# Attention with layer norm and a binary dense branch on one core: a duo's block of weighing behind its first maximum in place of its second

## Chip, cores and metric

The kernel runs on one core of a Trainium2 chip. The metric is the device time of one execution in microseconds (us); the program has a single core, so its time is that core's.

## What is computed

The input is 16 batches of 1024 rows of 256 values. Each row is normalised (mean and variance over the 256). The normalised rows go through an attention layer with 16 heads of 16 values, against 1024 keys and values that all batches share, and through a dense layer whose weights are only signs. The result is the sum of both, the normalised rows and the input. Cut to what matters:

```python
xn = layernorm(x)                              # x: (16, 1024, 256)
q = relu(xn @ Wq.T + bq); k = relu(keys @ Wk.T + bk); v = relu(values @ Wv.T + bv)
score = einsum('bhsd,bhtd->bhst', heads(q), heads(k)) / sqrt(16)
a = einsum('bhst,bhtd->bhsd', softmax(score, axis=-1), heads(v))
attn = transpose(a, (0, 1, 3, 2)).reshape(q.shape) + xn
w = (weights >= 0) * 2 - 1
x + attn + clip((xn @ w.T) * scale + bias, -100, 100)
```

## The kernel before

A batch is done in two half-steps of 8 heads each, so there are 32 of them, and each half-step has three kinds of work in flight: the exponentials and the weighing of one half (named `att` in the code), the row maxima of the next half, and the end of the half before (`last`). The softmax needs, for each row of queries, the maximum of its scores. So the scores are multiplied twice: once with queries as rows, for the maxima, and once with keys as rows, with the maxima's negative in three extra rows of the stack (51 rows of the array in place of 48), for the exponentials.

**Duos.** A half-step is a loop over 32 duos (`DUOS`). In one duo TensorE issues, in order:

- `scores` (line 440) for two units, called a and b here. A unit is two matmuls of 128x512, one for each side: side 0 stands on rows 0 to 63 of the array, side 1 on rows 64 to 127. The unit's tile of 128x1024 in PSUM (`score_ps`, two tiles) goes to ScalarE, which writes the exponentials (line 591) to `probs`.
- between the two units, in some duos, a job (`do_job`): a dense product (lines 514, 516), a projection of queries (lines 499 to 503) or a turn of normalised rows (line 491). The first half-step of a batch has jobs in duos 1, 3, 5, 7, 10 and 12 (four dense, two projections), the second in duos 1, 3, 6 and 9 (two turns, two projections). A job takes one of the two `score_ps` tiles, so b goes to the tile that a had, and waits until a's exponential is done.
- four `maxima` (line 471), m0 to m3: one matmul each, 48 rows by 128x512. Sides alternate, m0 and m2 on side 0, m1 and m3 on side 1. Each fills one bank of a ring of three (`RING`), and VectorE reduces each bank to one column of maxima (line 679). A maximum takes the bank of the one three places before it, so its weight load waits until that one is reduced.
- `weigh` (line 454): eight matmuls of 128 rows and 32 columns by 512, which multiply exponentials of an earlier quad of units by the values and ones, and sum them in `value_ps`. In the first duo of a quad it waits for that quad's exponentials, of which the last belongs to the duo before.

The maxima run 48 tiles (`LEAD`) ahead, so that at duo 20 a half-step's own 128 are through; VectorE then makes the maxima's negative and its three terms (`split_maxima`, lines 688 to 699) between the reductions of duos 20 and 21, and in duo 22 TensorE turns them (`turn_maxima`, line 480), behind that duo's fourth maximum and in a ring bank of its own, from which ScalarE copies them (line 604). VectorE also does, between the reductions, the reciprocal of the sums (line 711, behind the reductions of duo 7), and in first half-steps the statistics of the next batch (line 704, one each behind duos 15 to 22) and their aggregates (line 707).

The order on each engine is written out by hand: every engine runs `half_step` over the same duos and waits on semaphores. GpSimd splits and normalises, and the SP queue loads queries and moves the results; neither touches the ring. In the first half-step of the first batch there is no weighing and no `scores` yet, in the second one the weighing starts at duo 2, and in the last three half-steps there are fewer maxima or none.

Of the kernel before, what the change touches and what calls it, by code (L numbers as in the profile page):

```python
# [26 lines left out]
def attention_block(nc: bass.Bass, x, keys_t, values_t, wq_t, bq, wk_t, bk, wv_t, bv, wf_t, scale, bias, out):  # L27
# [34 lines left out]
    with ctx:  # L62
# [173 lines left out]
        def duo_maxima(d):  # L236

            return [(LEAD + 4 * d + k, (4 * d + k + (d > ROWS_DUO)) % RING) for k in range(4)]
# [3 lines left out]
        def duo_job(hh, some, d):  # L242

            if some and d in JOB_DUOS[hh]:
                return JOBS[hh][JOB_DUOS[hh].index(d)], JOB_DUOS[hh].index(d)
            return None, None

        def score_tile(u, hh, some):

            return (u + (sum(2 * d + 1 <= u for d in JOB_DUOS[hh]) if some else 0)) % 2  # L250
# [159 lines left out]
        def _(pe):  # L410
# [20 lines left out]
            def scores(b, hh, att, u, to):  # L431

                pair, a, tc = unit_of(u)
                ab, ah = att
                if u == 0:
                    pe.wait_ge(s_rows[ah], ab * 32 + 32)
                ps = tile(b, to, s_probs, 2 * UNITS, (hh - 1) * UNITS + u + 1)
                for side in range(SIDES):
                    rows = slice(side * SIDE, side * SIDE + KM)
                    mm = pe.matmul(ps[:, side * BANK:(side + 1) * BANK],  # L440
                                   kstack[rows, ah * PAIRS + pair, tc * P:(tc + 1) * P],
                                   qstack[ah][rows, pair, a * BANK:(a + 1) * BANK], start=True, stop=True)
                mm.then_inc(s_scores, 1)

            def weigh(b, hh, q, c):

                g, a, tp = quad_of(q)
                if c == 0:
                    pe.wait_ge(s_probs, b * 2 * UNITS + hh * UNITS + GROUP * (q + 1))
                    if tp == 0:  # L450
                        wait(pe, s_taken, b * 8 + hh * 4 + q // 4)
                for h4 in range(GROUP):
                    side, j = h4 // 2, h4 % 2
                    mm = pe.matmul(value_ps[h4 * 32:(h4 + 1) * 32, :],  # L454
                                   vones[:, 2 * tp + c, hh * HALF + side * PAIRS + 2 * g + j, :, :],
                                   probs[:, q % 2 * GROUP + c * 2 + j, side * BANK:(side + 1) * BANK],
                                   start=(tp == 0 and c == 0), stop=(tp == NTC // 2 - 1 and c == 1))
                if c == 1:
                    mm.then_inc(s_pv, 1)

            def maxima(b, hh, n, to):

                where = place(b, hh, n)
                if where is None:
                    return
                nb, nh, side, pair, st, th = where
                if n % (TILES // 2) == 0:
                    pe.wait_ge(s_load[nh][pair // 2], nb * LOADS + LOADS)
                rows = slice(side * SIDE, side * SIDE + KS)
                ps = bank(b, to, s_mx, 2 * TILES, hh * TILES + n + 1)  # L470
                pe.matmul(ps[:, :], qstack[nh][rows, pair, st * P:(st + 1) * P],  # L471
                          kstack[rows, nh * PAIRS + pair, th * BANK:(th + 1) * BANK],
                          start=True, stop=True).then_inc(s_mm, 1)

            def turn_maxima(b, hh, to):
                ps = bank(b, to, s_mrow, 2, hh + 1)
                pe.wait_ge(s_ms, b * 2 + hh + 1)
                rows = ps[0:MROWS * HALF, :].bitcast(BF16)
                for st in range(NST):
                    mm = pe.transpose(rows[:, st * P:(st + 1) * P], mparts[:, st, :, :, :], identb[:, :])  # L480
                mm.then_inc(s_mT, 1)
# [71 lines left out]
            def half_step(b, hh, now, att, last, prep, ahead):  # L553
                if hh == 0:

                    for held in (users, tile_users):
                        for n, (s, per, k, shift) in held.items():
                            held[n] = (s, per, k, shift - 1)
                some = ahead or (now and hh == 0)
                for d in range(DUOS):  # L560
                    most = duo_maxima(d)
                    job, n = duo_job(hh, some, d)
                    if att:
                        scores(b, hh, att, 2 * d, score_tile(2 * d, hh, some))
                    if job:
                        do_job(b, hh, *job, (2 * d + 1 + n) % 2)
                    if att:
                        scores(b, hh, att, 2 * d + 1, score_tile(2 * d + 1, hh, some))
                    if now:
                        for n, to in most[:2]:  # L570
                            maxima(b, hh, n, to)
                    if last if d < 2 else att:
                        weigh(*(last if d < 2 else att), (d // 2 - 1) % QUADS, d % 2)
                    if now:
                        for n, to in most[2:]:
                            maxima(b, hh, n, to)
                        if d == ROWS_DUO:
                            turn_maxima(b, hh, ROWS_BANK)

            run(pe, half_step)  # L580


# [389 lines left out]
```

## Time and profile before

| what | value |
|---|---|
| median of 3 runs | 3135.45 us (3134.95 to 3135.62) |
| the profiled execution's own time | 3134.44 us |
| its span (first to last instruction) | 3132.6 us |
| TensorE (PE) busy | 3009.5 us (96%) |
| VectorE (DVE) busy | 2636.9 us (84%) |
| ScalarE (ACT) busy | 2205.8 us (70%) |
| GpSimd (POOL) busy | 989.4 us (32%) |
| mean granted clock of TensorE | 0.970 of full speed |

Busy time of TensorE counts a matmul from its load on, with an end that is modelled, so 96% does not mean that the array streams all the time. "PEld" is the load of a matmul's weights, which shows when the matmul was let go. In a timeline the idle time before an instruction stands in brackets, with the engine that ended it; "issue" is an engine that waited for nothing that the profile shows. "PE ring L471" are the maxima's matmuls, "DVE mx L679" their reductions, "PE score_ps L440" the scores, "PE value_ps L454" the weighing.

### The profile page before, as it was taken

The page shows a single profiled execution, that of the slowest core. Times are in us where ns is not written, and L with a number is a line of the kernel's source. Part 1 is how long each engine was busy: PE and PEld are TensorE (multiplying, and loading weights), DVE is VectorE, ACT ScalarE, POOL GpSimd, SP SyncE. Part 2 cuts the span into 40 slices and gives each one's busy share as a digit, 9 for nine tenths or more (in the row PEclk, how much of TensorE's full clock was granted, in tenths as well). Part 3 has the DMA queues.
Part 4 walks back from the last instruction along what each step waited for, and adds up shares of the span by engine and source line. Part 5 has one row for each costly group of instructions (what it writes and reads, how often), then busy time and mean ns, then how long its engine had stood idle before and what let it go on. Part 6 is the DMA issues. An engine that isn't in the chain of part 4 may idle for free.

```text
span 3132.6 us, 59067 instructions
## 1 busy us (share of the span) xinstructions
PE 3009.5 (96%) x17860; PEld 1250.8 (40%) x17860; DVE 2636.9 (84%) x4554; ACT 2205.8 (70%) x2377; POOL 989.4 (32%) x1007
## 2 busy tenths in 40 slices
PE   7999999999999999999999999999999999999996
PEld 3444334344443434434343443434344343444331
DVE  3888988889898888989888898988889888888850
ACT  1047777777777777777777777777777777777786
POOL 4232413333232343323234231423424133332101
PEclk6579999999999999999999999999999999999998
DMA  6001112121121211111121111112111111211111
GB/s 114 24 29 40 57 57 57 59 59 32 57 63 50 60 62 50 39 58 56 57 59 59 45 43 64 50 60 62 52 42 53 58 55 59 60 30 57 50 44 42
DMA packets 73733, 166.11 MB, mean 53 GB/s; under 512 B 27395, under 2 KB 28422, under 8 KB 71430
## 3 DMA queue, kind: packets, MB, share of 16 engines
q1 hardware_dynamic: 73478, 162.61, 17.8%
q8 instruction: 172, 2.82, 0.4%
q14 instruction: 83, 0.68, 0.1%
HBM read 36.71 MB, written 17.83 MB: 17 GB/s over the span
## 4 chain that ended last, share of the span: by engine, by line
PE 60%; DVE 21%; issue 14%; ACT 3%; POOL 2%; DVEq 0%; DMA 0%; POOLq 0%; ACTq 0%
PE ring L471 25%; PE value_ps L454 24%; DVE mx L679 19%; PE score_ps L440 4%; ACT probs L591 3%; PE score_ps L514 1%; PE score_ps L499 1%; PE score_ps L516 1%; PE score_ps L501 1%; PE score_ps L503 1%; POOL fin L773 1%; PE ring L480 1%; DVE stats L704 1%; PE ring L546 1%; PE ring L544 0%
## 5 line engine op out<-in xcount | busy, mean ns | idle before, releaser
L679 DVE TENSOR_REDUCE mx<-ring 128x1 f32<-128x512 f32 x4096 | 2564.7, 681 | 372.1 <-PE ring L471 347.7
L591 ACT ACTIVATE probs<-score_ps 128x1024 f32<-128x1024 f32 x2048 | 1996.2, 1021 | 656.1 <-PE score_ps L440 648.8
L471 PE MATMUL ring<-kstack,qstack 48*128 48x512 f32 x4096 | 1401.1, 482 | 64.0 <-DVE mx L679 5.8
L471 PEld LDWEIGHTS ring<-kstack,qstack 48*128 48x128 f32 x4096 | 587.1, 188 | 1325.7 <-DVE mx L679 1254.4
L454 PE MATMUL value_ps<-probs,vones 128*32 128x512 f32 x8192 | 1091.6, 605 | 1.0 <-ACT probs L591 0.3
L440 PE MATMUL score_ps<-qstack,kstack 51*128 51x512 f32 x4096 | 734.2, 411 | 13.6 <-ACT probs L591 8.7
L773 POOL TENSOR_TENSOR dense<-dense,affine 128x512 f32<-128x512 f32 x128 | 163.5, 1277 | 963.1 <-ACT dense L632 961.8
L440 PEld LDWEIGHTS score_ps<-qstack,kstack 51*128 51x128 f32 x4096 | 394.1, 186 | 148.5 <-ACT probs L591 89.8
L454 PEld LDWEIGHTS value_ps<-probs,vones 128*32 128x32 f32 x8192 | 161.4, 108 | 263.0 <-issue 261.8
L773 POOL TENSOR_TENSOR fin<-fin 128x1024 f32<-128x1024 f32 x32 | 76.2, 2381 | 510.7 <-DMA fin<-recip 510.7
L773 POOL TENSOR_TENSOR varp<-meanvar,const 128x4 f32<-128x4 f32 x32 | 6.4, 200 | 488.1 <-DVE meanvar L707 488.1
L773 POOL TENSOR_TENSOR xnT_high<-proj,const 128x1024 fp32r<-128x1024 f32 x32 | 60.7, 1896 | 123.5 <-ACT proj L618 123.5
L711 DVE RECIPROCAL sums<-sums 128x64 f32<-128x64 f32 x32 | 17.4, 543 | 95.5 <-DMA sums<-fin 95.5
L773 POOL TENSOR_TENSOR fin<-base_cur,fin 128x1024 f32<-128x1024 f32 x32 | 93.0, 2907 | 3.7 <-POOL fin L773 2.3
L598 ACT ACTIVATE taken<-value_ps 128x512 f32<-128x512 f32 x128 | 76.6, 598 | 14.3 <-PE value_ps L454 6.3
L627 ACT ACTIVATE proj<-score_ps,bq_sb 128x512 f32<-128x512 f32 x64 | 44.0, 687 | 58.7 <-PE score_ps L503 53.1
L773 POOL TENSOR_TENSOR parts<-proj,parts 128x512 fp32r<-128x512 f32 x64 | 82.0, 1281 | 5.0
L773 POOL TENSOR_TENSOR base_new<-xin,dense 128x512 f32<-128x512 f32 x64 | 82.0, 1282 | 2.6
L604 ACT ACTIVATE proj<-ring 24x1024 f32<-24x1024 bf16 x32 | 32.4, 1014 | 68.7 <-PE ring L480 68.7
L632 ACT ACTIVATE dense<-score_ps 128x512 f32<-128x512 f32 x64 | 38.2, 597 | 58.1 <-PE score_ps L516 51.5
L773 POOL TENSOR_TENSOR xnT_low<-proj,xnT_high 128x1024 fp32r<-128x1024 f32 x32 | 75.9, 2373 | 2.5
L773 POOL TENSOR_TENSOR xin<-xin,xn 128x1024 f32<-128x1024 f32 x32 | 76.1, 2380 | 0.0
(66 smaller groups left out, 1071.8 us busy)
## 6 DMA issues: line engine op xcount, KB each, us to landing
qstack<-parts SPq DMA_DIRECT2D x768, 64.0 KB, 2.5
fin<-taken SPq DMA_DIRECT2D x256, 128.0 KB, 2.9
xin<-x SPq DMA_DIRECT2D x16, 1024.0 KB, 8.8
base_cur<-base_new SPq DMA_DIRECT2D x16, 1024.0 KB, 5.3
fin<-recip SPq DMA_DIRECT2D x32, 512.0 KB
out<-fin SPq DMA_DIRECT2D x32, 512.0 KB, 2.6
qstack<-proj SPq DMA_DIRECT2D x64, 48.0 KB
kstack<-base_cur SPq DMA_DIRECT2D x8, 256.0 KB, 12.1
```

The lines of the kernel that those rows point to most:

```text
L440: mm = pe.matmul(ps[:, side * BANK:(side + 1) * BANK], kstack[rows, ah * PAIRS + pair, tc * P:(tc + 1) * P], qstack[ah][rows, pair, a * BA ...
L454: mm = pe.matmul(value_ps[h4 * 32:(h4 + 1) * 32, :], vones[:, 2 * tp + c, hh * HALF + side * PAIRS + 2 * g + j, :, :], probs[:, q % 2 * GR ...
L471: pe.matmul(ps[:, :], qstack[nh][rows, pair, st * P:(st + 1) * P], kstack[rows, nh * PAIRS + pair, th * BANK:(th + 1) * BANK], start=True, ...
L480: mm = pe.transpose(rows[:, st * P:(st + 1) * P], mparts[:, st, :, :, :], identb[:, :])
L499: pe.matmul(ps[:, 0:BANK], wq_high[:, ic, cols], xnT_high[:, k, ic, :], start=(ic == 0), stop=False)
L591: nc.scalar.activation(probs[:, q % 2 * GROUP + u % GROUP, :], score_ps[src][:, :], ACT.Exp, scale=EXP_SCALE).then_inc(s_probs, 1)
L598: nc.scalar.activation(taken[:, a % 2, :], value_ps[:, :], ACT.Copy).then_inc(s_taken, 1)
L604: nc.scalar.activation(mrows[:, :], ring[ROWS_BANK][0:MROWS * HALF, :].bitcast(BF16), ACT.Copy).then_inc(s_mrow, 1)
L627: nc.scalar.activation(proj[:, k, :], score_ps[src][:, 0:BANK], ACT.Relu, bias=bq_sb[:, oc:oc + 1]).then_inc(s_qr, 1)
L632: nc.scalar.activation(dense[:, k % 2, :], score_ps[src][:, 0:BANK], ACT.Copy).then_inc(s_dense, 1)
L679: nc.vector.tensor_reduce(mx[:, mh, st, h, th:th + 1], ring[src][:, :], AX.X, ALU.max).then_inc(s_mx, 1)
L773: return nc.gpsimd.tensor_tensor(dst, in0, in1, op)
```

## The change

TensorE's order within a duo: the block of weighing stood behind the second maximum, and stands behind the first. The second maximum moves behind it, and then come the third and the fourth. The order on the other engines, the banks, the waits and the number of instructions stay.

```diff
                     if now:
-                        for n, to in most[:2]:
+                        for n, to in most[:1]:
                             maxima(b, hh, n, to)
                     if last if d < 2 else att:
                         weigh(*(last if d < 2 else att), (d // 2 - 1) % QUADS, d % 2)
                     if now:
-                        for n, to in most[2:]:
+                        for n, to in most[1:]:
                             maxima(b, hh, n, to)
                         if d == ROWS_DUO:
                             turn_maxima(b, hh, ROWS_BANK)
```

## Rows read from the trace of the kernel before

**Rows 1.** The page: busy time of the engines, and the chain by line.
```profile
PE 3009.5 (96%) x17860; PEld 1250.8 (40%) x17860; DVE 2636.9 (84%) x4554; ACT 2205.8 (70%) x2377; POOL 989.4 (32%) x1007
...
PE ring L471 25%; PE value_ps L454 24%; DVE mx L679 19%; PE score_ps L440 4%; ACT probs L591 3%; PE score_ps L514 1%; PE score_ps L499 1%; PE score_ps L516 1%; PE score_ps L501 1%; PE score_ps L503 1%; POOL fin L773 1%; PE ring L480 1%; DVE stats L704 1%; PE ring L546 1%; PE ring L544 0%
```

**Rows 2.** Waits of the whole span: us in total, times, longest us.
```profile
PEld ring L471 <- DVE mx L679: 1254.4, 1953, 1.7
...
DVE mx L679 <- PE ring L471: 347.7, 806, 40.4
```

**Rows 3.** Timeline, an ordinary duo, weight loads and one matmul row: start, length, instruction.
```profile
1520.21 0.19 PEld L471 LDWEIGHTS ring<-kstack,qstack 48*128 48x128 f32 x2 [0.84 <-DVE mx L679]
1520.32 0.42 PEld L440 LDWEIGHTS score_ps<-qstack,kstack 51*128 51x128 f32 x4
1520.54 0.64 PE L440 MATMUL score_ps<-qstack,kstack 51*128 51x512 f32 x4
1520.79 0.18 PEld L471 LDWEIGHTS ring<-kstack,qstack 48*128 48x128 f32 x1
1521.48 0.18 PEld L471 LDWEIGHTS ring<-kstack,qstack 48*128 48x128 f32 x1 [0.51 <-DVE mx L679]
1521.90 0.16 PEld L454 LDWEIGHTS value_ps<-probs,vones 128*32 128x32 f32 x8 [0.24 <-issue]
1522.90 0.19 PEld L471 LDWEIGHTS ring<-kstack,qstack 48*128 48x128 f32 x2 [0.84 <-DVE mx L679]
```

**Rows 4.** Timeline, the same duo, three of VectorE's reductions.
```profile
1520.74 0.69 DVE L679 TENSOR_REDUCE mx<-ring 128x1 f32<-128x512 f32 x1 [0.21 <-PE ring L471]
1521.35 0.68 DVE L679 TENSOR_REDUCE mx<-ring 128x1 f32<-128x512 f32 x1
...
1522.54 0.68 DVE L679 TENSOR_REDUCE mx<-ring 128x1 f32<-128x512 f32 x1
```

**Rows 5.** Timeline, a duo with a dense job, weight loads.
```profile
1583.77 0.19 PEld L471 LDWEIGHTS ring<-kstack,qstack 48*128 48x128 f32 x2 [0.84 <-DVE mx L679]
...
1584.43 0.19 PEld L514 LDWEIGHTS score_ps<-wf_sb,xnT_high 128*128 128x128 f32 x1 [0.37 <-issue]
...
1585.63 0.19 PEld L440 LDWEIGHTS score_ps<-qstack,kstack 51*128 51x128 f32 x2 [0.18 <-ACT probs L591]
...
1586.30 0.16 PEld L454 LDWEIGHTS value_ps<-probs,vones 128*32 128x32 f32 x8 [0.29 <-issue]
```

**Rows 6.** Timeline, behind the reciprocal, a duo with a projection: VectorE and TensorE.
```profile
1509.75 0.54 DVE L711 RECIPROCAL sums<-sums 128x64 f32<-128x64 f32 x1
1510.21 0.63 DVE L679 TENSOR_REDUCE mx<-ring 128x1 f32<-128x512 f32 x1
1510.71 0.49 PE L471 MATMUL ring<-kstack,qstack 48*128 48x512 f32 x1
1510.89 0.18 PEld L471 LDWEIGHTS ring<-kstack,qstack 48*128 48x128 f32 x1
1511.04 0.43 PE L440 MATMUL score_ps<-qstack,kstack 51*128 51x512 f32 x1
1511.56 0.19 PEld L499 LDWEIGHTS score_ps<-xnT_high,wq_high 128*128 128x128 f32 x1 [0.37 <-issue]
```

**Rows 7.** Timeline, the turn of the maxima and the duo behind it, weight loads.
```profile
1550.37 0.44 PEld L480 LDWEIGHTS ring<-identb,mparts 128*24 128x24 bf16 x8 [0.24 <-DVE mx L679]
...
1553.24 0.19 PEld L471 LDWEIGHTS ring<-kstack,qstack 48*128 48x128 f32 x2 [0.84 <-issue]
...
1554.04 0.19 PEld L440 LDWEIGHTS score_ps<-qstack,kstack 51*128 51x128 f32 x2 [0.50 <-ACT probs L591]
...
1554.14 0.19 PEld L471 LDWEIGHTS ring<-kstack,qstack 48*128 48x128 f32 x1
```

**Rows 8.** Timeline, VectorE with the statistics of the next batch.
```profile
1628.46 0.41 DVE L704 BATCH_NORM_STATS2 stats<-xin 128x6 f32<-128x256 f32 x1
1628.80 2.46 DVE L679 TENSOR_REDUCE mx<-ring 128x1 f32<-128x512 f32 x4
1631.18 0.41 DVE L704 BATCH_NORM_STATS2 stats<-xin 128x6 f32<-128x256 f32 x1
```

## The prediction

> **What bounds the kernel now.** I began with the page's shares and chain [rows 1]. TensorE (PE) is the engine that ends last for most of the span, but VectorE (DVE, the row maxima of line 679) has 19% of the chain, so neither is the bound alone: they hand the work to each other. The waits view says how [rows 2]: the weight load of the maxima (line 471) waits 1953 times for DVE, and DVE waits 806 times for that matmul. Then I read one ordinary duo by its weight loads and its reductions [rows 3, 4], a duo with a job [rows 5], the one stretch where a maximum is seen late [rows 6], the duo behind the turn of the maxima [rows 7], and DVE's statistics [rows 8].
>
> Below, m0 to m3 are a duo's four maxima, a and b its two score pairs, W its block of weighing; T is the start of the weight load behind W. TensorE's order per duo is a, b, m0, m1, W, m2, m3 before, and a, b, m0, W, m1, m2, m3 after. A maximum takes the bank that the maximum three places earlier held, so it waits for that one's reduction.
>
> An ordinary duo before [rows 3, 4]: T = 1520.21, m2 and m3 load together (they stand on different halves of the rows). a's matmuls start at T+0.33, m0 loads at T+0.58, when b starts. m1 loads only at T+1.27 (1521.48, "0.51 <-DVE mx"): its bank is that of m2 of the duo before, whose reduction starts at T+0.53 and takes 0.69, to T+1.22; 0.05 later m1 loads. W loads 0.42 later (T+1.69), and 1.00 later comes the next T (1522.90, T+2.69). So the duo's period is the loop 0.53 + 0.69 + 0.05 + 0.42 + 1.00 = 2.69: reduction, m1, W, m2, reduction. DVE alone needs 4 x 0.60 = 2.40 (1520.74 to 1522.54 is three steps), and TensorE stands idle for some 0.2 ahead of m1 (m0's stream ends near 0.58+0.24+0.24 = 1.06).
>
> **The change, part by part.** No instruction is added or removed. Per duo one matmul (m1) moves behind W; scalar, GpSimd and DMA orders stay.
>
> *Ordinary duo: nothing.* After the change m0 stands last before W, and m0 takes the bank of m1 of the duo before, which is now the first maximum behind W. The loop is reduction of m1 (from T+0.53, 0.69), 0.05, m0 (0.42), W (1.00): again 2.69, if m0 is ready to load before T+1.27.
>
> *m3 becomes late.* It takes the bank of m0 of its own duo. Before, m0's reduction was the third of four behind T; now it is the fourth: start T+0.53+0.61+0.60+0.60 = 2.34, end 3.02 with 0.68, which is T'+0.33 (T' the next T). m3 loads 0.05 later, T'+0.38, where before it loaded with m2 at T'. And it no longer runs beside a partner of its own: m1 and m2 go together, m3 behind them. All behind it moves by 0.38.
>
> *Where this is covered.* In an ordinary duo m0 can load 0.58 behind the last load (as from 1520.21 to 1520.79), so at 0.38+0.58 = 0.96, against the 1.27 at which DVE lets it: 0.31 of cover is left. Without that cover it would cost up to 0.38 a duo.
>
> *Where it isn't: duos with a job.* There a dense product, a projection or a turn stands between a and b, and TensorE is the bound from T to W [rows 5]: the job loads 0.66 behind T (1583.77 to 1584.43), b waits for the exponential of a (1585.63, "<-ACT probs"), itself fed by a, and W loads at 1586.30, 2.53 behind T, against 1.69 in an ordinary duo. No slack takes up a late a. That the price is one to one is shown in the duo behind the reciprocal [rows 6]: DVE is late by the reciprocal, m0's reduction ends at 1510.84, m3 loads alone at 1510.89 in place of 1510.71, and the job loads at 1511.56, 0.67 behind m3 and 0.85 behind T. a's first half starts at 1511.04, beside m3. So a job loads 0.66 to 0.67 behind the last load, paired or not, and now comes at 0.38+0.66 = 1.04: +0.38. Behind the job m0 alone takes what m0 and m1 together took, and the duo after a job starts its loop from T as before; nothing gives the 0.38 back. Count: half-steps of the second half have 4 jobs, of the first 6; with weighing and maxima both, 15 x 6 + 14 x 4 + 3 (the first batch's second half, whose first job comes before any weighing) = 149. The reciprocal falls before the fourth job of 14 of them; 135 x 0.38 = 51.3 us.
>
> The 14: the reciprocal puts the next reduction back by 0.46 (1509.75 to 1510.21), which is m0's; it starts at 2.34+0.46 = 2.80, takes 0.63 (1510.21), ends at T'+0.74, and m3 loads at 0.79, the job at 1.45. Before it was 0.85. 14 x 0.60 = 8.4 us.
>
> *The turn of the maxima (line 480)* stands behind m3 like a job, 30 times with weighing and maxima around it. Its own duo keeps its time, I take it: m0 waits there for the second reduction behind T (the turn takes a bank), as m1 did. But ScalarE's copy of it (line 604) and the exponentials behind move by 0.38. In the next duo b already waits for an exponential [rows 7]: 1554.04, T+0.80, "0.50 <-ACT probs", and m0 loads 0.10 behind it. b comes to 1.18, m0 can't stream before b is through, 1.18+0.10+0.24 = 1.52, where the loop wants 1.27+0.10: +0.15, or 0 if ScalarE catches up. The row shows it with nothing left to catch up with, so I take 0.15: 30 x 0.15 = 4.5 us.
>
> *Statistics.* In 8 duos of each first half-step DVE has one more operation [rows 8], 0.34 between the reductions (1628.46 to 1628.80), and the period is 2.72. m0's reduction then ends at T'+0.33+0.34-0.03 = 0.64, m3 loads at 0.69, m0 is ready at 1.27: the cover is just gone. Bounds: 0, or one stream of 0.24 (a to b: 0.58 less 0.33, and a little) in 8 x 15 duos = 29 us. I take 0, since rows 6 show that a's first half runs beside a lone m3, and b's second half will so run beside m0.
>
> Bounds of the job term: below, if m3 finds its bank free, it still streams alone behind m1, 0.24: 149 x 0.24 = 36 us; above, 0.38 as taken.
>
> The Trainium skill has a rule that speaks against a lone m3. The row first: the loads of a go out at 1520.32, 0.11 behind the loads of m2 and m3, and a streams at 1520.54, with no load of its own showing although it stands on the same rows as the two matmuls in flight [rows 3]. The page "TensorE: Matmul & The Clock Gate", section "Part 3: Packing small matmuls", says that a weight load overlaps a matmul in flight only when the row group differs. By the rule the half of a that shares m3's rows would show its load (rival 5); by the row it is hidden, and the sum leaves it out.
>
> Sum: 51.3 + 8.4 + 4.5 = 64.2 us. The profiled execution took 3134.44 (span 3132.6, 1.8 around it), 1.0 under the median of 3135.45. 3134.4 + 64.2 = **3199**.
>
> **The rivals.** (1) The serial stream alone is paid, the wait of m3 is covered: 3134 + 36 = 3170. For it: DVE could reach m0 sooner if it idles less behind W. Against: four reductions in a row need 2.40 from T+0.53 [rows 4].
> (2) More than the sum: the statistics' duos lose their 29 us: 3199 + 29 = 3228. For it: a cover of 0.00. Against: a's first half beside m3 [rows 6].
> (3) No change: the late job is hidden, the period from W to W in a duo with a job being set elsewhere (a DMA, GpSimd behind the dense product): 3134. Against: in rows 5 each step follows the one before on TensorE or through a's exponential.
> (4) Faster: W comes one maximum sooner, and where DVE no longer holds back the matmul before it, the loop breaks. Its place is m0's load: if that need not wait for the reduction of m1, W loads at 0.96+0.42 in place of 1.69, and the duo falls to DVE's 2.40. 0.29 in each of the 806 duos in which DVE now waits [rows 2] is 234 us, less the 64: 2964. It decides where that reduction ends before T+0.91; against it stand its start at 0.53 and its 0.69.
> (5) In the duos with a job the load of a's second half shows: a pair's load to its stream is 0.33 less one stream of 0.24, 0.09; 149 x 0.09 = 13 us, 3212. Against: the load of 1520.32 [rows 3]. The rule of the Trainium skill on row groups, above, would have it so.
>
> **How the numbers follow.** The forecast 0.65, with its own range of 3186 to 3209; (1) 0.10, (2) 0.10, (3) 0.07, (4) 0.05, (5) 0.03. The range takes in (1), (5) and what of (2) falls short of its bound: 3167 to 3226. Under 0.2% (6 us) this kernel can't be told from no change: faster 0.05 by (4), same 0.07 by (3), slower 0.88.
>
> **What would show it.** Right: ordinary duos stay at 2.69 between weighing loads; m3's load stands alone, some 0.38 behind the pair's, waiting for DVE; duos with a dense job go from 3.53 (2.53 + 1.00) to 3.9; DVE's waits for TensorE grow by some 60 us. Wrong: an ordinary period off by 0.02 is already 16 us over 800 duos; m3 loading at T or right behind m1 (rival 1); statistics' duos at 2.8 or more (rival 2); a period under 2.6 (rival 4).

## The result, and the profile after

The changed kernel takes 3213.68 us (median of 4 runs, 3212.44 to 3215.03) against 3135.43, a ratio of 1.025 (95% interval 1.0232 to 1.0268): 78 us slower. The forecast was 3199 in a range of 3167 to 3226; the direction and four fifths of the size are right. The span of the profiled execution went from 3132.6 to 3213.0.

The page of the changed kernel: busy time of the engines, and the chain by line.

```profile
PE 3075.5 (96%) x17860; PEld 1271.4 (40%) x17860; DVE 2643.2 (82%) x4554; ACT 2196.4 (68%) x2377; POOL 989.6 (31%) x1007
...
PE ring L471 29%; PE value_ps L454 24%; PE score_ps L440 10%; DVE mx L679 10%; ACT probs L591 3%; PE score_ps L514 1%; PE score_ps L499 1%; DVE stats L704 1%; PE score_ps L516 1%; PE score_ps L503 1%; PE score_ps L501 1%; DMA kstack<-base_cur 1%; PE ring L480 1%; POOL fin L773 1%; DVE sums L711 0%
```

Nothing new shows in the shares: the same instructions, TensorE as "busy" as before [rows 1]. DVE's part of the chain fell from 19% to 10%, so more of the path is TensorE's own order now. The waits tell more.

Waits of the changed kernel: us in total, times, longest.

```profile
PEld ring L471 <- DVE mx L679: 1344.5, 2572, 1.1
...
DVE mx L679 <- PE ring L471: 438.5, 937, 37.0
```

The maxima wait for DVE 2572 times in place of 1953 [rows 2], about one time more in each ordinary duo: that is m3. DVE in turn waits 91 us more.

An ordinary duo of the changed kernel, weight loads, to hold against [rows 3]; the last line is that of the next duo's first load.

```profile
1562.55 0.18 PEld L471 LDWEIGHTS ring<-kstack,qstack 48*128 48x128 f32 x2 [0.84 <-DVE mx L679]
1562.92 0.18 PEld L471 LDWEIGHTS ring<-kstack,qstack 48*128 48x128 f32 x1 [0.19 <-DVE mx L679]
...
1563.83 0.18 PEld L471 LDWEIGHTS ring<-kstack,qstack 48*128 48x128 f32 x1 [0.38 <-DVE mx L679]
1564.25 0.16 PEld L454 LDWEIGHTS value_ps<-probs,vones 128*32 128x32 f32 x8 [0.24 <-issue]
1565.25 0.19 PEld L471 LDWEIGHTS ring<-kstack,qstack 48*128 48x128 f32 x2 [0.84 <-DVE mx L679]
1565.62 0.18 PEld L471 LDWEIGHTS ring<-kstack,qstack 48*128 48x128 f32 x1 [0.19 <-DVE mx L679]
```

And VectorE beside it, as [rows 4]: four reductions in one line, of which m1's is the first and m0's the last.

```profile
1563.09 2.48 DVE L679 TENSOR_REDUCE mx<-ring 128x1 f32<-128x512 f32 x4 [0.21 <-PE ring L471]
```

T is 1562.55. m1 and m2 load together, m3 alone at T+0.37, m0 at T+1.28, W at T+1.70, the next T at 2.70. m0's reduction ends at 1563.09 + 2.48 = 1565.57, and 0.05 later m3 loads (1565.62). So an ordinary duo has the very period it had (2.70), with another maximum in each place.

A duo with a dense job, as [rows 5].

```profile
1624.76 0.18 PEld L471 LDWEIGHTS ring<-kstack,qstack 48*128 48x128 f32 x2 [0.84 <-DVE mx L679]
1625.14 0.18 PEld L471 LDWEIGHTS ring<-kstack,qstack 48*128 48x128 f32 x1 [0.19 <-DVE mx L679]
...
1625.80 0.19 PEld L514 LDWEIGHTS score_ps<-wf_sb,xnT_high 128*128 128x128 f32 x1 [0.36 <-issue]
...
1626.98 0.18 PEld L440 LDWEIGHTS score_ps<-qstack,kstack 51*128 51x128 f32 x2 [0.17 <-ACT probs L591]
1627.09 0.19 PEld L471 LDWEIGHTS ring<-kstack,qstack 48*128 48x128 f32 x1
1627.63 0.16 PEld L454 LDWEIGHTS value_ps<-probs,vones 128*32 128x32 f32 x8 [0.36 <-issue]
```

The job loads 1.04 behind T in place of 0.66, and it is 0.66 behind m3's load. W loads 2.87 behind T in place of 2.53.

The turn of the maxima, as [rows 7].

```profile
1589.73 0.19 PEld L471 LDWEIGHTS ring<-kstack,qstack 48*128 48x128 f32 x2 [0.84 <-DVE mx L679]
1590.10 0.18 PEld L471 LDWEIGHTS ring<-kstack,qstack 48*128 48x128 f32 x1 [0.18 <-DVE mx L679]
1591.02 0.44 PEld L480 LDWEIGHTS ring<-identb,mparts 128*24 128x24 bf16 x8 [0.73 <-DVE mx L679]
```

The load that is T of that duo in the kernel before, which [rows 7] leaves out:

```profile
1549.95 0.18 PEld L471 LDWEIGHTS ring<-kstack,qstack 48*128 48x128 f32 x2 [0.84 <-DVE mx L679]
```

VectorE beside the turn of the changed kernel: the reduction of m1 of that duo.

```profile
1590.28 0.69 DVE L679 TENSOR_REDUCE mx<-ring 128x1 f32<-128x512 f32 x1 [0.23 <-PE ring L471]
```

The turn's load stands at T+1.29, 0.92 behind m3 (before: at T+0.42). It waits for DVE, and it goes 0.05 behind the end of m1's reduction (1590.28 + 0.69 = 1590.97). The turn has no bank beside the ring of three: it takes the third one, which m1 of the same duo held.

**Where the 80 us are.** Each execution has 1024 blocks W. The distance from the first load of one to the first load of the next, after less before, by kind of duo:

| from W to W | number | us each | sum |
|---|---|---|---|
| with a job | 135 | 0.353 | 47.6 |
| with a job, behind the reciprocal | 14 | 0.592 | 8.3 |
| with the turn | 30 | 0.417 | 12.5 |
| behind the turn | 30 | 0.115 | 3.5 |
| over a second half-step's end | 15 | 0.320 | 4.8 |
| with VectorE's split of the maxima (two a half-step) | 60 | 0.027 | 1.6 |
| all others, statistics among them | 739 | 0.002 | 1.6 |

That is 79.9 of the span's 80.4. W comes 0.34 to 0.35 later and not the 0.38 by which the job is late, since it loads 1.83 behind the job's first load in place of 1.87 [rows 5].

One kind of duo shows in the changed kernel itself what part of that is a wait. In the first job of a first half-step the duo ahead has been held up at the end of the kernel's loop, so DVE has caught up, and m3 finds its bank free and loads right behind m1 and m2:

```profile
1618.32 0.29 PEld L471 LDWEIGHTS ring<-kstack,qstack 48*128 48x128 f32 x3 [0.84 <-DVE mx L679]
...
1619.22 0.19 PEld L514 LDWEIGHTS score_ps<-wf_sb,xnT_high 128*128 128x128 f32 x1 [0.37 <-issue]
```

There the job loads 0.90 behind T, and these 15 duos lose 0.24 on average, where the others lose some 0.35. A late m3 that stands alone but does not wait costs that much.

### The profile page after: what moved, and what is told of

It reads as the page before. It is cut to its first block, busy times and chain, and to the rows that moved or that the text cites. A ratio compares the mean times of both kernels' runs of the same rounds, so it can differ in the third digit from the quotient of the medians.

```text
span 3213.0 us, 59067 instructions
## 1 busy us (share of the span) xinstructions
PE 3075.5 (96%) x17860; PEld 1271.4 (40%) x17860; DVE 2643.2 (82%) x4554; ACT 2196.4 (68%) x2377; POOL 989.6 (31%) x1007
## 4 chain that ended last, share of the span: by engine, by line
PE 69%; issue 13%; DVE 12%; ACT 3%; POOL 1%; DMA 1%; SPq 0%; DVEq 0%; POOLq 0%; ACTq 0%
PE ring L471 29%; PE value_ps L454 24%; PE score_ps L440 10%; DVE mx L679 10%; ACT probs L591 3%; PE score_ps L514 1%; PE score_ps L499 1%; DVE stats L704 1%; PE score_ps L516 1%; PE score_ps L503 1%; PE score_ps L501 1%; DMA kstack<-base_cur 1%; PE ring L480 1%; POOL fin L773 1%; DVE sums L711 0%
## 5 line engine op out<-in xcount | busy, mean ns | idle before, releaser
L471 PEld LDWEIGHTS ring<-kstack,qstack 48*128 48x128 f32 x4096 | 575.3, 188 | 1373.2 <-DVE mx L679 1344.5
L440 PE MATMUL score_ps<-qstack,kstack 51*128 51x512 f32 x4096 | 948.0, 427 | 18.7 <-ACT probs L591 9.9
L440 PEld LDWEIGHTS score_ps<-qstack,kstack 51*128 51x128 f32 x4096 | 465.9, 185 | 142.2 <-ACT probs L591 91.8
```

The source lines that it names most:

```text
L440: mm = pe.matmul(ps[:, side * BANK:(side + 1) * BANK], kstack[rows, ah * PAIRS + pair, tc * P:(tc + 1) * P], qstack[ah][rows, pair, a * BA ...
```

## Experiments

The names a, b, m0 to m3, W and T are the prediction's. Each kernel's difference is against the changed kernel unless it says otherwise.

**W behind the third maximum** (against the kernel before): does a maximum without a partner cost, with no wait?

```diff
-                        for n, to in most[:2]:
+                        for n, to in most[:3]:
...
-                        for n, to in most[2:]:
+                        for n, to in most[3:]:
```

> W behind the third maximum: a, b, m0, m1, m2, W, m3. Theory: a job pays two things in the changed kernel, the wait of m3 for the reduction of m0 and the stream of a maximum without a partner. Here m3 stands first behind W and waits for nothing, but m2 streams alone ahead of W, so only the stream is paid: 149 x 0.24 = 36 us. The loop reduction of m3, m2, W, m3 is again 2.69 in an ordinary duo. The duo behind the turn loses too: m2 takes the bank from which ScalarE copies the turned maxima, some 1.0 later than m1 could go in the kernel before, of which 0.4 shows, 30 x 0.4 = 12 us. Sum 3135 + 48 = 3183. Rival 'only the wait costs': 3147. Rival 'any other place than behind the second costs the same': 3214.

Measured: 3199.63 us, ratio to before 1.0216 (1.0199 to 1.0233). Weight loads of a dense job and of the duo behind it:

```profile
1617.04 0.18 PEld L471 LDWEIGHTS ring<-kstack,qstack 48*128 48x128 f32 x1 [0.84 <-DVE mx L679]
...
1617.69 0.19 PEld L514 LDWEIGHTS score_ps<-wf_sb,xnT_high 128*128 128x128 f32 x1 [0.36 <-issue]
...
1618.88 0.19 PEld L440 LDWEIGHTS score_ps<-qstack,kstack 51*128 51x128 f32 x2 [0.19 <-ACT probs L591]
1618.99 0.42 PEld L471 LDWEIGHTS ring<-kstack,qstack 48*128 48x128 f32 x3
1619.77 0.16 PEld L454 LDWEIGHTS value_ps<-probs,vones 128*32 128x32 f32 x8 [0.36 <-issue]
...
1622.19 0.18 PEld L471 LDWEIGHTS ring<-kstack,qstack 48*128 48x128 f32 x1 [0.42 <-DVE mx L679]
1622.62 0.16 PEld L454 LDWEIGHTS value_ps<-probs,vones 128*32 128x32 f32 x8 [0.25 <-ACT probs L591]
```

m3 stands alone behind W and waits for nothing new: the job loads 0.65 behind T, where before it was 0.66. Ahead of W three maxima load in a row, and W is 0.89 behind b's load in place of 0.67 [rows 5]: 0.22, the stream alone. So of the changed kernel's 0.35 to 0.37 a job, 0.22 is the lost partner (0.24 in the forecast) and some 0.14 the wait, as the first jobs above have it too. The sum was too low by 17 because I missed that DVE, with three banks to reduce from W on, comes late to m3's: the next W is 2.85 away, 0.14 more, in the 149 duos behind a job (22 us). The jobs themselves cost 32 us and not 36. Both rivals miss the duo with the job: it loses neither nothing nor 0.35.

**W behind all four** (against the kernel before): is the period really the loop across W?

```diff
-                        for n, to in most[:2]:
+                        for n, to in most[:4]:
...
-                        for n, to in most[2:]:
+                        for n, to in most[4:]:
```

> W behind all four maxima: a, b, m0 to m3, W. Theory: the period of an ordinary duo is a loop from a reduction over the maximum three places later, over all that stands between that maximum and the next, to the next one's reduction. Between m3 and the next m0 stand now W, a and b: 0.69 + 0.05 + 0.42 + 1.00 + 0.58 + 0.43 = 3.17, 0.48 more in some 840 duos, 400 us, and the duos with a job some 0.8 more, 120 us: 3650. Rival 'the period is what TensorE has to stream, or DVE to reduce': the maxima stand in two pairs here and TensorE changes its tiling no more often, so not slower than 3135.

Measured: 3659.71 us (one execution). Two ordinary duos' loads:

```profile
1786.71 0.18 PEld L471 LDWEIGHTS ring<-kstack,qstack 48*128 48x128 f32 x1 [0.98 <-DVE mx L679]
1787.14 0.16 PEld L454 LDWEIGHTS value_ps<-probs,vones 128*32 128x32 f32 x8 [0.25 <-issue]
1788.13 0.30 PEld L440 LDWEIGHTS score_ps<-qstack,kstack 51*128 51x128 f32 x4 [0.84 <-ACT probs L591]
...
1789.88 0.18 PEld L471 LDWEIGHTS ring<-kstack,qstack 48*128 48x128 f32 x1 [0.98 <-DVE mx L679]
```

From m3's load to the next one's it is 3.17, as the loop has it, though TensorE has no more to stream than in the other orders. The rival has fallen. The total is nearer to the forecast than its parts: a duo with a job lost 1.03 on average where 0.8 was forecast, the others together 370 us and not 400.

**W second in duos 22 and 23 alone**: what holds the turn?

```diff
+                    ahead_of = 2 if d in (ROWS_DUO, ROWS_DUO + 1) else 1
...
-                        for n, to in most[:1]:
+                        for n, to in most[:ahead_of]:
...
-                        for n, to in most[1:]:
+                        for n, to in most[ahead_of:]:
```

> The changed kernel, with W behind the second maximum in duos 22 and 23 of a half-step alone. Theory: the 0.42 that the changed kernel loses in each duo of the turn is the turn's wait for the bank of m1 of the same duo, which stands behind W there; with m1 ahead of W the turn waits for nothing. 30 x (0.42 + 0.11) = 16 us come back, less about 0.05 at the two places where the order changes: 3199. Rival 'the turn is late because m3 ahead of it is late': nothing comes back but 30 x 0.1, 3211, and the turn's load stands 1.3 behind T.

Measured: 3210.71 us, ratio to before 1.025 (1.0233 to 1.0267). The total is the rival's 3211 and not the forecast's 3199, but it says little, since the change of order took back what the turn gave; the rows decide:

```profile
1585.94 0.19 PEld L471 LDWEIGHTS ring<-kstack,qstack 48*128 48x128 f32 x2 [0.84 <-DVE mx L680]
1586.38 0.44 PEld L480 LDWEIGHTS ring<-identb,mparts 128*24 128x24 bf16 x8 [0.25 <-DVE mx L680]
...
1590.04 0.19 PEld L440 LDWEIGHTS score_ps<-qstack,kstack 51*128 51x128 f32 x2 [0.50 <-ACT probs L592]
...
1590.70 0.16 PEld L454 LDWEIGHTS value_ps<-probs,vones 128*32 128x32 f32 x8 [0.37 <-issue]
```

With m1 ahead of W the turn loads 0.44 behind T, and from W to W that stretch takes what it took before (0.00 more, against 0.42). The edit also puts m3 back beside m2, so by itself it does not tell the wait for m1's bank from a late m3. The changed kernel's rows do: there the turn goes 0.05 behind the end of m1's reduction, and 0.92 behind m3, where 0.44 behind the last load is enough here. So the wait for m1's bank is the cause. The stretch into duo 22, where the order goes back to that of before, loses 0.60. On the way out, behind duo 23, I had counted on nearly all of it coming back (the forecast has 0.05 for both places together), but only some 0.3 did. There b waits for ScalarE (1590.04), which by my reading keeps W from going sooner; that wait stood in the trace of before [rows 7].

**W second in the duos with a job and ahead of them**: do the 56 us sit there?

```diff
+                    ahead_of = 2 if d in JOB_DUOS[hh] or d + 1 in JOB_DUOS[hh] else 1
...
-                        for n, to in most[:1]:
+                        for n, to in most[:ahead_of]:
...
-                        for n, to in most[1:]:
+                        for n, to in most[ahead_of:]:
```

> The changed kernel, with W behind the second maximum in the duos with a job and in the duo ahead of each, behind the first elsewhere. Theory: the 56 us that duos with a job lose come from m3 of the duo ahead, which loads late and alone. In the order of before it loads with m2. Where the order goes back to that of before, m1 waits 0.6 longer (for the second reduction behind T), where it leaves it, W comes 0.55 sooner, some 75 such pairs, 4 us. 3214 - 53 + 4 = 3165. Rival 'a duo with a job loses by its own order': as much, but the duos with a job at 3.5 and the duos ahead at 2.7 would not come together. Rival 'the loss is spread over all duos': 3214 less a small part.

Measured: 3154.5 us, ratio to before 1.0065 (1.0048 to 1.0082). The duos with a job are back at the times of before (within 0.03 on average in each of the ten places), and the kernel takes 59 us less than the changed one. Leaving the order of before and coming back to it, in the loads of W and of the maxima:

```profile
1504.48 0.16 PEld L454 LDWEIGHTS value_ps<-probs,vones 128*32 128x32 f32 x8 [0.29 <-issue]
...
1506.61 0.16 PEld L454 LDWEIGHTS value_ps<-probs,vones 128*32 128x32 f32 x8 [0.37 <-issue]
...
1508.89 0.18 PEld L471 LDWEIGHTS ring<-kstack,qstack 48*128 48x128 f32 x1 [0.41 <-DVE mx L680]
1509.49 0.18 PEld L471 LDWEIGHTS ring<-kstack,qstack 48*128 48x128 f32 x1 [0.41 <-DVE mx L680]
1509.91 0.16 PEld L454 LDWEIGHTS value_ps<-probs,vones 128*32 128x32 f32 x8 [0.24 <-issue]
```

From W to W it is 2.13 to the first (m0 waits for nothing there), 3.30 to the second (m0 and m1 each wait for a reduction): 0.57 won, 0.60 lost. Of the 11 us that the forecast was too high, the duos with a job gave back 56 in place of 53; the 4.8 at the loop's end no longer show, since duo 0, whose first job follows, waits there for m1's bank anyway; and the pairs cost some 2 in place of 4 (0.02 to 0.03 each). The last 1 or 2 us are not attributed.

**m3 behind the next duo's b**: is W's place itself free?

```diff
+                    late = duo_maxima(d - 1)[3] if d else (LEAD - 1, 2)
...
-                        for n, to in most[:1]:
-                            maxima(b, hh, n, to)
+                        if d or not first:
+                            maxima(b, hh, *late)
+                        if d == ROWS_DUO + 1:
+                            turn_maxima(b, hh, ROWS_BANK)
+                        maxima(b, hh, *most[0])
...
-                        for n, to in most[1:]:
+                        for n, to in most[1:3]:
                             maxima(b, hh, n, to)
-                        if d == ROWS_DUO:
-                            turn_maxima(b, hh, ROWS_BANK)
```

ScalarE's copy of the turned maxima moves in the same way, to between the two exponentials of duo 23; `first` is the very first half-step.

> The changed kernel, with m3 of a duo moved behind b of the next one, where it goes beside m0: a, b, m3 of the duo before, m0, W, m1, m2; the turn goes with it, between that m3 and m0, and ScalarE's copy of the turned maxima between the two exponentials of that duo. W still stands between m0 and m1. Theory: all that the change costs is that m3 is late and alone ahead of a (and the turn and the loop's end behind it); the place of W between m0 and m1 itself costs nothing. So 3135, 3130 to 3142. Rival 'W behind the first maximum costs by itself': 3170 to 3214.

Measured: 3134.99 us, ratio to before 1.0004 (0.9994 to 1.0013). Weight loads of a duo with a dense job: m1 and m2 at T, the job, then m3 of the duo before with m0, and W.

```profile
1580.77 0.19 PEld L471 LDWEIGHTS ring<-kstack,qstack 48*128 48x128 f32 x2 [0.84 <-DVE mx L682]
...
1581.43 0.19 PEld L514 LDWEIGHTS score_ps<-wf_sb,xnT_high 128*128 128x128 f32 x1 [0.37 <-issue]
...
1582.74 0.27 PEld L471 LDWEIGHTS ring<-kstack,qstack 48*128 48x128 f32 x2
1583.30 0.16 PEld L454 LDWEIGHTS value_ps<-probs,vones 128*32 128x32 f32 x8 [0.29 <-issue]
```

The job is 0.66 and W 2.53 behind T, as in the kernel before [rows 5]. From W to W ordinary duos take 2.70, duos with a job 3.52 and 3.91, the turn 3.30, the loop's end 2.70. W between m0 and m1 is free as such; what cost 78 us is m3 (and with it the turn and the loop's end) ahead of a.

**W in two halves** (against the kernel before): if the loop is the bound, less between neighbours must shorten it.

```diff
+                    cols = slice(half * BANK // 2, (half + 1) * BANK // 2)
...
-                    if att:
+                    weighed = last if d < 2 else att
+                    if att and d % 8 == 2:
                         scores(b, hh, att, 2 * d + 1, score_tile(2 * d + 1, hh, some))
                     if now:
                         for n, to in most[:2]:
                             maxima(b, hh, n, to)
-                    if last if d < 2 else att:
-                        weigh(*(last if d < 2 else att), (d // 2 - 1) % QUADS, d % 2)
+                    if weighed:
+                        weigh(*weighed, (d // 2 - 1) % QUADS, d % 2, 0)
+                    if att and d % 8 != 2:
+                        scores(b, hh, att, 2 * d + 1, score_tile(2 * d + 1, hh, some))
                     if now:
                         for n, to in most[2:]:
                             maxima(b, hh, n, to)
-                        if d == ROWS_DUO:
-                            turn_maxima(b, hh, ROWS_BANK)
+                    if weighed:
+                        weigh(*weighed, (d // 2 - 1) % QUADS, d % 2, 1)
+                    if now and d == ROWS_DUO:
+                        turn_maxima(b, hh, ROWS_BANK)
```

`weigh` takes which half as its last argument, and does the columns `cols` of it. The edit moves b as well: it stands behind the first half in place of ahead of m0.

> The kernel before, with the block of weighing in two halves of 256 columns: a, m0, m1, first half, b, m2, m3, second half (in one duo of eight the block is whole and b stands ahead of m0, as before), the turn behind the second half. Theory of the loop: between m1 and m2 stand half a block and b, between m3 and m0 half a block and a; 0.69 + 0.05 + 0.42 + 0.57 + 0.34 + 0.43 = 2.50 in place of 2.69, in some 600 ordinary duos 115 us less; duos with a job, which TensorE bounds, pay one more set of loads and changes of tiling, 0.1 each, 15 us: 3035, 3000 to 3070. Rival 'the streams of TensorE set the period': each half has its own loads, slower than 3135.

Measured: 3097.61 us, ratio to before 0.9888 (0.9871 to 0.9904): faster than the kernel before and the changed one. Loads of one ordinary duo and the next duo's first (line 460 is W, 477 the maxima):

```profile
1546.42 0.16 PEld L460 LDWEIGHTS value_ps<-probs,vones 128*32 128x32 f32 x8 [0.24 <-issue]
1546.99 0.19 PEld L440 LDWEIGHTS score_ps<-qstack,kstack 51*128 51x128 f32 x2 [0.41 <-issue]
1547.10 0.32 PEld L477 LDWEIGHTS ring<-kstack,qstack 48*128 48x128 f32 x2
1547.66 0.16 PEld L460 LDWEIGHTS value_ps<-probs,vones 128*32 128x32 f32 x8 [0.24 <-issue]
1548.23 0.19 PEld L440 LDWEIGHTS score_ps<-qstack,kstack 51*128 51x128 f32 x2 [0.41 <-issue]
1548.34 0.34 PEld L477 LDWEIGHTS ring<-kstack,qstack 48*128 48x128 f32 x2
1548.92 0.16 PEld L460 LDWEIGHTS value_ps<-probs,vones 128*32 128x32 f32 x8 [0.24 <-issue]
```

A period of 2.50 to 2.51, as forecast. No load here waits for DVE any more, so in these duos TensorE's own steps are the bound: 0.57 + 0.67 + 0.57 + 0.69 = 2.50. That is also what the loop gives, so this run does not tell the two apart. The gain is a third of the forecast, and 3097.61 lies outside its range. Most jobs cost 0.33 more and not 0.1, 36 us over all duos with a job in place of 15. And each whole block among halves loses some 0.5 over three duos, against three of 2.51, so the duos at and beside a whole block gain nothing.

**Halves behind the jobs alone** (against the halves):

```diff
+                    whole = not now or d <= JOB_DUOS[hh][-1] or d % 8 == 2
...
```

Where `whole` holds, W and b stand as in the kernel before.

> As the halves of the run before, but only behind the last duo with a job of a half-step (from duo 13 of the first, from duo 10 of the second), whole in the order of the kernel before elsewhere. Theory: in a duo with a job TensorE is the bound, and there the halves cost 0.33 each (3.86 in place of 3.52) by their added loads and changes of tiling, 150 x 0.33 = 50 us, while the ordinary duos between the jobs lose what they had gained, 0.19 each in some 8 a batch, and the changes of order in the stretch of jobs, 0.5 each, go: 3098 - 50 + 23 - 15 = 3056, 3045 to 3075. Rival 'the duos with a job pay for something else in the halves, and the ordinary ones carry the gain': 3098 or more.

Measured: 3089.79 us, ratio to before 0.9856 (0.984 to 0.9872), the fastest here. The duos with a job are back at 3.52 and 3.91, so it was the halves that cost them time. But the forecast was too low by 34, outside its range, and the result is nearer to the rival's 3098. Against the run before, from a duo's first load of W to the next duo's, the duos with a job gave back 34 us and not 50, the ordinary duos up to the last job lost 32 and not 23, and the duos at and beside a whole block gave back 7 and not 15.

## Why the prediction was right, and where it was short

The mechanism came out: the loop holds in ordinary duos, and a late, lone m3 is paid where a job stands behind a. The size came out less well. 3213.68 lies above the forecast's own range of 3186 to 3209. It lies in the wide range by the room kept for rivals 2 and 5, and neither of them came true; that part was luck. In the span, 80 us came in place of 64: the jobs 4 less and the duo behind the turn 1 less than forecast, the turn 12.5 more, the loop's end 4.8 more, small terms 3 more.

*The loop.* Right. "Reduction, m0, W, m1, reduction" gave 2.70, as before; the 739 other duos of the table differ by 0.002 us on average, and 3.17 with W behind all four is the same reckoning.

*m3 late by 0.38, covered in ordinary duos.* Right: 0.37, with the load of m0 at T+1.28. The statistics' duos lost nothing (2.71 to 2.72 before and after), so rival 2 is out.

*Duos with a job.* Forecast 135 x 0.38 = 51.3, measured 47.6; behind the reciprocal 8.4 and 8.3. That "m0 alone takes what m0 and m1 together took" was off by 0.04 (1.83 for 1.87), which with the first jobs' 0.24 makes the difference. Rival 1 (stream without wait) is out by the row "0.19 <-DVE mx" and holds only in those first jobs; rival 3 is out by the measured size, rival 4 by the unmoved period.

*The load behind a lone m3.* The job loads 0.66 behind m3, no more than behind a pair before [rows 5, 6], so a's second half shows no load of its own, though it follows m3 on the same rows. By its sentence that a load overlaps only when the row group differs, the Trainium skill's page "TensorE: Matmul & The Clock Gate", section "Part 3: Packing small matmuls", would have such a load wait (the same section also lets a load go ahead into a background weight buffer). This trace does not bear the wait out, and rival 5 is out.

*The turn: the step that failed.* "Its own duo keeps its time, I take it": 0 was forecast, 12.5 us measured. I had followed m0 behind the turn to its bank, and not the turn to its own. It takes the third bank of the ring, and its last user is m1 of the same duo, which the change puts behind W: the turn's load moved from T+0.42 to T+1.29. That is the largest part of the 15 us between forecast and result. The duo behind it, forecast at 4.5, measured 3.5.

*Left out:* the end of the kernel's loop, 4.8 us. There, too, a stands behind m3. Before, a's load is at T+0.59:

```profile
1574.83 0.19 PEld L471 LDWEIGHTS ring<-kstack,qstack 48*128 48x128 f32 x2 [0.84 <-DVE mx L679]
1575.42 0.38 PEld L440 LDWEIGHTS score_ps<-qstack,kstack 51*128 51x128 f32 x4 [0.40 <-issue]
```

Now it is at T+1.17, 0.81 behind m3:

```profile
1615.25 0.19 PEld L471 LDWEIGHTS ring<-kstack,qstack 48*128 48x128 f32 x2 [0.84 <-DVE mx L679]
1615.61 0.18 PEld L471 LDWEIGHTS ring<-kstack,qstack 48*128 48x128 f32 x1 [0.18 <-DVE mx L679]
1616.42 0.31 PEld L440 LDWEIGHTS score_ps<-qstack,kstack 51*128 51x128 f32 x4 [0.62 <-issue]
```

The engine waits 0.62 for "issue", which was 0.40. Of the 0.58 that a is later, 0.36 is m3's lateness; the other 0.22 lies between the last load and a. I read the idle time as the loop's jump, which must pass behind the waiting m3, where before it stood behind a maximum that didn't wait. That is a reading and not shown: m3 behind the next b brings back 2.70 there, but that takes the wait away altogether, and what makes the 0.22 stays open.

## What to carry to other kernels

With a ring of n banks, write down for every user of a bank, the rare ones too, whose reduction it waits for, and check each of them when the order moves: the common case came out to 0.002 us, and the largest miss was the one user that comes once in a half-step. The period that the two engines hand to each other went here with the largest gap between two neighbours of the ring: moving W from one gap to the next left 2.70, putting it with a and b into one gap gave 3.17, and spreading the halves of W, a and b over two gaps gave 2.50, where TensorE's own steps come to as much. What moves into idle time of one stretch is paid in full, or nearly, in another where the same engine has no idle time: the late m3 cost 0.00 in an ordinary duo and 0.35 in one with a job.

## Not expected of the hardware

A block of eight weighing matmuls takes 1.00 from its load to the next load, half of its columns 0.57: 0.14 more for the two halves together. But in most duos with a job the halves cost 0.33, so this 0.14 is not the whole of it there; what the rest is stays open.
